# A graph network's two narrow layers: TensorE's products ahead of its turning back, and ScalarE's lift of the means moved behind its result rows

## The chip, the cores and the metric

The kernel runs on one core of a Trainium2 chip. A core has five engines with a queue of instructions each: TensorE (PE: matrix products and transposes), VectorE (DVE), ScalarE (ACT), GpSimd (POOL: here it issues the gathers) and SyncE (SP: here it issues the other DMAs). Every engine works through its own queue in order and waits on semaphores that others raise. The metric is the device time of one execution in microseconds (us); lower is better.

## What is computed

Inputs are 100000 nodes with 128 features and 50000 edges (`src`, `dst`), sorted by `dst`. Four graph layers follow one another, each with a residual and a layer norm. Two of them matter here, the second (a mean over neighbours) and the third (dot-product attention):

```python
def _layernorm(x, axis=-1, eps=1e-05):
    m = jnp.mean(x, axis=axis, keepdims=True)
    v = jnp.var(x, axis=axis, keepdims=True)
    return (x - m) / jnp.sqrt(v + eps)
...
# L1: mean over neighbours
neigh_mean = neigh_sum / jnp.maximum(deg, 1.0)[:, None]
out = node_feats @ W_self.T + b_self + (neigh_mean @ W_neigh.T + b_neigh)
return jax.nn.relu(out)
...
# L2: dot-product attention
scores = jnp.sum(q_n[src] * k_n[dst], axis=-1) * scale
alpha = e / denom[dst]                       # e: softmax over the edges of one dst
h_agg = jax.ops.segment_sum(alpha[:, None] * msg_n[src], dst, num_segments=n)
return h @ WS_w.T + WS_b + h_agg
...
x = _layernorm(x + _L1_gnn_ref(...), axis=-1)
x = _layernorm(x + _L2_gnn_ref(...), axis=-1)
```

The first layer is a similar mean with batch norm, the fourth a stack of five attention layers.

## The kernel before

The edges lie in 128 partitions and 392 columns, `GT` = 4 columns to a batch: `NB` = 98 batches of 512 edges, and `CB` = 7 batches to a chunk, so `NK` = 14 chunks. Nodes that receive an edge are worked on in this edge order; all other nodes were done before in a dense stage. The function `norm_layer(kind)` does one layer of this part. It is called twice, `norm_layer("mean")` and then `norm_layer("att")`; five calls of `edge_layer` follow, which the change leaves alone.

In `norm_layer` each engine has a loop over `b` of `NB + 6` rounds, in which it works at several batches at once, each at another stage (the number in brackets is the batch):

- POOL gathers rows of neighbours by indirect DMA, 4 to a batch in the mean layer (L2060), and 8 in the attention layer (L2060 and L2065, 56 to a chunk). The ring holds two chunks: a gather for batch b waits until batch b - 14 is used (`e_used`, raised at L2354).
- DVE: `lift_own(b-1)` copies turned own rows to `w_b` (L2367); `step`/`close` sum up the neighbours of the four columns (L2343, L2359); `invert(b-3)`; `stats(b-2)` (L2373) takes the layer norm's statistics from what PE's `add_own(b-2)` left in PSUM; `shift(b-3)` (L2397) then finishes the factors of batch b-3 (`e_fac`); `aggregate(b-2)` (L2381); `take_out(b-5)` (L2413, in attention L2420 and L2421). In the attention layer `score_a` of the next chunk stands behind `shift` of every seventh round (L2299 and on); it waits for that chunk's gathers.
- ACT: `root(b-3)` (L2237), `mean(b)` scales the sums to means `y_b` (L2216), `bias(b-1)` writes `h_b` (L2231), `lift(b)` copies turned means from PSUM to `yt_b` (L2224, `e_yt`), `scale(b-3)` normalizes the result rows into `eo` (L2246, `e_nrm`), and `lift_out(b-4)` copies turned result rows to `z_b` (L2255, `e_zt`).
- PE: `turn_out(b-4)` turns result rows (L2154), `product_out(b-5)` multiplies them by the next layer's weights (L2169 in the mean layer, L2167 in attention), `product(b-1)` makes the wide products of means and own rows (L2132, L2133), `add_own(b-2)` adds the residual and turns `h_b` back (L2142, L2144), `turn_own(b)` turns own rows (L2123), and `turn(b)` turns the means (L2111).

The order on each engine is the order in which the loop calls these functions. These waits tie the engines together: `lift(b)` waits for `turn(b)`; `product(b)` waits for `lift(b)` and `lift_own(b)`; `bias(b)` waits for `product(b)`; `stats(b)` waits for `add_own(b)`; `scale(b)` waits for `shift(b)`; `turn_out(b)` waits for `scale(b)` and for `lift_out(b-1)`, which frees its PSUM bank; `lift_out(b)` waits for `turn_out(b)`; `take_out(b)` waits for `product_out(b)`.

Of the kernel before, what the change touches and what calls it, by code (L numbers as in the profile page):

```python
# [74 lines left out]
def gnn(nc, t, out):  # L75
# [7 lines left out]
    NB = COLS // GT  # L83
# [12 lines left out]
    with ctx, nc.allow_non_contiguous_dma(reason="single columns of weights and of edge lists"):  # L96
# [1925 lines left out]
        def norm_layer(kind):  # L2022
# [20 lines left out]
            def width(b):  # L2043
                return GT if b < NB else 1

            def own_rows(b):

                if b == NB:
                    return hfix[:, 0:D].unsqueeze(1)
                return h_own[:, b % HE]  # L2050

            with nc.Block() as block:
# [51 lines left out]
                def _(pe):  # L2104
                    def turn(b):
                        n = width(b)
                        pe.wait_ge(e_y.h, e_y.at(b + 1))
                        if b >= 1:
                            pe.wait_ge(e_yt.h, e_yt.at(b))
                        for j in range(n):  # L2110
                            mm = pe.transpose(bank[0][:, j * D:(j + 1) * D], y_b[:, b % 3, j, :], ident[:, :])  # L2111
                        mm.then_inc(e_t.h, 1)
# [13 lines left out]
                    def product(b):  # L2126
                        n = width(b)
                        pe.wait_ge(e_yt.h, e_yt.at(b + 1))
                        pe.wait_ge(e_ot.h, e_ot.at(b + 1))
                        if b >= 1:  # L2130
                            pe.wait_ge(e_w.h, e_w.at(b))
                        pe.matmul(bank[2][:, 0:n * D], wa, yt_b[:, b % 3, 0:n * D], start=True, stop=False)  # L2132
                        pe.matmul(bank[2][:, 0:n * D], ws, w_b[:, b % 3, 0:n * D], start=False, stop=True).then_inc(e_mm.h, 1)  # L2133

                    def add_own(b):

                        n = width(b)
                        pe.wait_ge(e_w.h, e_w.at(b + 1))
                        if b >= 2:
                            pe.wait_ge(e_nrm.h, e_nrm.at(b - 1))  # L2140
                        o = pair[0][:, b % 2 * GT * D:b % 2 * GT * D + n * D]
                        pe.matmul(o, ident[:, :], own_rows(b).rearrange("p j d -> p (j d)"), start=True, stop=False)  # L2142
                        for j in range(n):
                            mm = pe.matmul(o[:, j * D:(j + 1) * D], h_b[:, b % 3, j * D:(j + 1) * D], ident[:, :],  # L2144
                                           start=False, stop=j == n - 1)
                        mm.then_inc(e_back.h, 1)

                    def turn_out(b):
                        n = width(b)
                        pe.wait_ge(e_nrm.h, e_nrm.at(b + 1))  # L2150
                        if b >= 1:
                            pe.wait_ge(e_zt.h, e_zt.at(b))
                        for j in range(n):
                            mm = pe.transpose(bank[3][:, j * D:(j + 1) * D], eo[:, b % 4, j, 0:D], ident[:, :])  # L2154
                        mm.then_inc(e_tz.h, 1)
# [14 lines left out]
                        mm.then_inc(e_out.h, 1)  # L2170

                    for b in range(NB + 6):
                        if 0 <= b - 4 < NB:
                            turn_out(b - 4)
                        if 0 <= b - 5 < NB:
                            product_out(b - 5)
                        if 0 <= b - 1 < NB:
                            product(b - 1)
                        if 0 <= b - 2 < NB:
                            add_own(b - 2)  # L2180
                        if b < NB:
                            turn_own(b)
                            turn(b)
# [16 lines left out]
                @block.scalar  # L2200
                def _(act):
                    def exps(k):
                        act.wait_ge(e_score.h, e_score.at(k + 1))
                        act.activation(x_all[:, 0:2, CN * k:CN * (k + 1)], e_all[:, 0:2, :], ACT.Exp).then_inc(e_exp.h, 1)

                    def mean(b):

                        act.wait_ge(e_st.h, e_st.at(b + 1))
                        if att:
                            act.wait_ge(e_sa.h, e_sa.at(b // CB + 1))  # L2210
                        if b >= 3:
                            act.wait_ge(e_t.h, e_t.at(b - 2))
                        for j in range(GT):
                            c = GT * b + j
                            f = sc_all[:, c:c + 1] if att else inv_cnt[:, c:c + 1]
                            ins = act.activation(y_b[:, b % 3, j, :], st_b[:, b % 4, j, :], ACT.Identity, scale=f)  # L2216
                        ins.then_inc(e_y.h, 1)

                    def lift(b):
                        n = width(b)  # L2220
                        act.wait_ge(e_t.h, e_t.at(b + 1))
                        if b >= 3:
                            act.wait_ge(e_mm.h, e_mm.at(b - 2))
                        act.copy(yt_b[:, b % 3, 0:n * D], bank[0][:, 0:n * D]).then_inc(e_yt.h, 1)  # L2224

                    def bias(b):
                        n = width(b)
                        act.wait_ge(e_mm.h, e_mm.at(b + 1))
                        if b >= 3:
                            act.wait_ge(e_back.h, e_back.at(b - 2))  # L2230
                        act.activation(h_b[:, b % 3, 0:n * D], bank[2][:, 0:n * D], func,  # L2231
                                       bias=norm_c[:, k_bias:k_bias + 1]).then_inc(e_w.h, 1)

                    def root(b):
                        n = width(b)
                        act.wait_ge(e_var.h, e_var.at(b + 1))
                        act.activation(sd4[:, b % 2, 0:n], mv4[:, b % 2, 0:n, 1], ACT.Sqrt).then_inc(e_std.h, 1)  # L2237

                    def scale(b):
                        n = width(b)  # L2240
                        act.wait_ge(e_fac.h, e_fac.at(b + 1))
                        if b >= 4:
                            act.wait_ge(e_put[b % 4].h, e_put[b % 4].at(16 * (b // 4)))
                        for j in range(n):
                            o = pair[0][:, b % 2 * GT * D + j * D:b % 2 * GT * D + (j + 1) * D]
                            ins = act.activation(eo[:, b % 4, j, 0:D], o, ACT.Identity, bias=mv4[:, b % 2, j, 0:1],  # L2246
                                                 scale=mv4[:, b % 2, j, 1:2])
                        ins.then_inc(e_nrm.h, 1)

                    def lift_out(b):  # L2250
                        n = width(b)
                        act.wait_ge(e_tz.h, e_tz.at(b + 1))
                        if b >= 2:
                            act.wait_ge(e_out.h, e_out.at(b - 1))
                        act.copy(z_b[:, b % 2, 0:n * D], bank[3][:, 0:n * D]).then_inc(e_zt.h, 1)  # L2255

                    if att:
                        exps(0)
                    for b in range(NB + 6):
                        if att and b % CB == 4 and b // CB + 1 < NK:  # L2260
                            exps(b // CB + 1)
                        if 0 <= b - 3 < NB:
                            root(b - 3)
                        if b < NB:
                            mean(b)
                        if 0 <= b - 1 < NB:
                            bias(b - 1)
                        if b < NB:
                            lift(b)
                        if 0 <= b - 3 < NB:  # L2270
                            scale(b - 3)
                        if 0 <= b - 4 < NB:
                            lift_out(b - 4)
                    if att:
                        act.wait_ge(t_d2a.h, t_d2a.at(1))
                        act.activation(wqt[:, :], wq[:, :], ACT.Exp)
                        act.activation(fx[:, 6:8], fx[:, 4:6], ACT.Exp).then_inc(t_a2d.h, 1)
                        act.wait_ge(t_a2d.h, t_a2d.at(1))
                        act.sem_inc(t_a2p.h, 1)
                    lift(NB)  # L2280
                    bias(NB)
                    root(NB)
                    scale(NB)
                    lift_out(NB)
# [771 lines left out]
```

## Time and profile before

| | us |
|---|---|
| median of 3 runs | 13769.23 |
| lowest and highest | 13764.95, 13772.83 |
| profiled execution, its own time | 13808.33 |
| its span | 13806.0 |

| of the span | share |
|---|---|
| PE busy | 65% |
| DVE busy | 66% |
| ACT busy | 47% |
| POOL busy | 52% |

| stretch of the span | us |
|---|---|
| mean layer, first to last `mean` instruction | 7820.1 to 8780.8 |
| attention layer, first gather to last `take_out` copy of the loop | 8826.9 to 10061.9 |

No engine is busy all through. The profile's page gives shares over the whole span; what bounds the two layers is to be read in stretches of their own. The trace also gives the clock that the throttle granted to TensorE (PEclk), as a share of full speed; it has two levels, 1.2 and 2.4 GHz.

### The profile page before, as it was taken

To read this page: it belongs to the slowest core of one execution; us is meant where nothing else is said; L and a number is where in the kernel's file an instruction comes from. 1 tells how busy PE (TensorE), PEld (TensorE's weight loads), DVE (VectorE), ACT (ScalarE), POOL (GpSimd) and SP (SyncE) were. 2 spreads that over 40 slices of the span, in tenths; PEclk is the share of its full clock that TensorE was granted. 3 is DMA by queue.
4 is the path that set the end of the run, shared out by engine and by line. 5 is a ranking of instruction groups with operands and counts; after the bars stand their busy time and mean duration, and the time that the engine had idled before them with its cause. 6 is when DMAs were issued, how large, how long until landed. Compare 5 with 4: busy or idle time off the path is not lost. (4 is left out here: it accounts for less than half of the span.)

```text
span 13806.0 us, 184949 instructions
## 1 busy us (share of the span) xinstructions
PE 8959.7 (65%) x49289; PEld 6778.8 (49%) x49289; DVE 9086.0 (66%) x29960; ACT 6512.5 (47%) x15432; POOL 7155.3 (52%) x6481
## 2 busy tenths in 40 slices
PE   5663056666667779999999777466644556565830
PEld 5662046656665557777777555344433333333410
DVE  7883268878875567777777544355567768677840
ACT  4441035545546656666666444244445444443333
POOL 7774776656640012222222333376466757575657
PEclk9996577878879999999999888777878889887765
DMA  5552245544548854444444333233245556564632
GB/s 179 187 188 100 83 151 164 162 138 162 163 133 263 261 184 154 155 154 155 154 155 153 121 105 105 74 95 94 77 140 185 165 148 177 147 174 144 176 112 81
DMA packets 1073915, 2042.83 MB, mean 148 GB/s; under 512 B 179270, under 2 KB 338342, under 8 KB 1069182
## 3 DMA queue, kind: packets, MB, share of 16 engines
q1 hardware_dynamic: 891148, 1679.54, 36.6%
q0 software_dynamic: 175680, 347.00, 10.0%
q8 instruction: 422, 6.91, 0.2%
q14 instruction: 599, 4.91, 0.1%
q10 hardware_dynamic: 6066, 4.48, 0.1%
HBM read 1063.76 MB, written 982.31 MB: 148 GB/s over the span
## 5 line engine op out<-in xcount | busy, mean ns | idle before, releaser
L2555 POOL DMA_INDIRECT grows<-gat_tab,new_i x1568 | 1737.3, 1108 | 845.3 <-issue 503.4
L2060 POOL DMA_INDIRECT grows<-tab_y,new_i x784 | 765.3, 976 | 858.0 <-DVEq L2354 465.4
L1567 POOL TENSOR_TENSOR res<-y,norm_rows 128x512 f32<-128x512 f32 x196 | 248.5, 1268 | 1605.6 <-ACT y L1759 1605.6
L2655 PE MATMUL pair<-turn_w,h_b 128*128 128x130 f32 x3144 | 505.5, 310 | 700.7 <-DVE h_b L2834 631.5
L1801 DVE SCALAR_TENSOR_TENSOR hl<-wt 128x512 f32<-128x512 f32 x588 | 525.1, 893 | 585.2 <-ACT wt L1735 585.2
L1759 ACT ACTIVATE y<-uo,mvs 128x128 f32<-128x128 f32 x1568 | 646.9, 485 | 551.8 <-DVE mvs L1869 551.7
L444 POOL TENSOR_TENSOR acc_p<-acc_p,s_out 128x512 f32<-128x512 f32 x392 | 593.1, 1513 | 521.9 <-DVE s_out L847 516.0
L565 PE MATMUL bank<-sage_r,s_ht 128*128 128x128 f32 x4704 | 689.3, 293 | 258.6 <-DVE s_out L847 124.8
L1567 POOL TENSOR_TENSOR res<-yin,norm_rows 128x512 f32<-128x512 f32 x196 | 332.3, 1696 | 999.9 <-DMA yin<-tab_y 997.0
L575 PE MATMUL bank<-ident,s_y 128*128 128x128 f32 x1179 | 269.0, 368 | 887.9 <-ACT s_y L669 886.4
L2373 DVE BATCH_NORM_STATS2 st6e<-pair 128x6 f32<-128x128 f32 x786 | 175.4, 286 | 999.0 <-PE pair L2144 999.0
L2655 PEld LDWEIGHTS pair<-turn_w,h_b 128*128 128x128 f32 x3144 | 434.0, 213 | 778.4 <-DVE h_b L2834 688.1
L648 ACT ACTIVATE s_ht<-bank,bn_col 128x512 f32<-128x512 f32 x392 | 304.6, 777 | 1005.8 <-PE bank L557 1003.4
L565 PEld LDWEIGHTS bank<-sage_r,s_ht 128*128 128x128 f32 x4704 | 619.2, 205 | 325.5 <-issue 258.6
L2817 DVE SCALAR_TENSOR_TENSOR y_b<-st_b,sc_all,hsa 128x128 f32<-128x128 f32 x1960 | 676.9, 345 | 139.7 <-ACT hsa L2688 139.5
L1683 PEld LDWEIGHTS pair<-turn_w,hl 128*128 128x128 f32 x4704 | 602.1, 191 | 191.1 <-issue 190.1
L669 ACT ACTIVATE s_y<-s_state,inv_cnt 128x128 f32<-128x128 f32 x1176 | 375.6, 390 | 677.0 <-DVE s_state L769 677.0
L2805 DVE SCALAR_TENSOR_TENSOR st_b<-st_b,x_all,grows 128x128 f32<-128x128 f32 x1960 | 677.2, 346 | 17.6
L2823 DVE SCALAR_TENSOR_TENSOR fixv<-st_b,fixm,fixv 128x128 f32<-128x128 f32 x1960 | 672.4, 343 | 0.0
L2619 PE MATMUL bank<-ident,y_b 128*128 128x128 f32 x1965 | 346.1, 305 | 501.5 <-DVE y_b L2817 489.3
L557 PE MATMUL bank<-ident,s_xin 128*128 128x128 f32 x2352 | 444.4, 323 | 319.7 <-DMA s_xin<-sage_tab 281.6
L2619 PEld LDWEIGHTS bank<-ident,y_b 128*128 128x128 f32 x1965 | 270.7, 158 | 764.7 <-DVE y_b L2817 578.5
(501 smaller groups left out, 30891.0 us busy)
## 6 DMA issues: line engine op xcount, KB each, us to landing
gat_tab<-rows_o SPq DMA_DIRECT2D x776, 260.0 KB, 2.6
gat_tab<-eo SPq DMA_DIRECT2D x392, 260.0 KB, 2.9
spare<-gat_tab SPq DMA_DIRECT2D x392, 260.0 KB
sage_tab<-s_out SPq DMA_DIRECT2D x388, 256.0 KB
spare<-own_x SPq DMA_DIRECT2D x294, 256.0 KB
zin<-sage_tab SPq DMA_DIRECT2D x146, 512.0 KB, 4.5
tab_y<-sk_yo SPq DMA_DIRECT2D x146, 512.0 KB, 7.1
tab_y<-y SPq DMA_DIRECT2D x194, 260.0 KB, 2.3
```

What stands on the lines that cost most here:

```text
L444: pool.tensor_tensor(acc_p[0:m], acc_p[0:m], outd[0:m, q % DR, :, 0:D], ALU.add).then_inc(d_summed.h, 1)
L565: mm = pe.matmul(O_D[:, j * D:(j + 1) * D], s_ht[:, q % 2, j * D:(j + 1) * D], wr, start=True, stop=True)
L1567: pool.tensor_tensor(res[k][:, q % RES[k]], a, bc(b, GT), ALU.add).then_inc(d_res[k].h, 1)
L1683: mm = pe.matmul(o[:, at:at + W], a[:, k * D:(k + 1) * D], turn_w[:, l, :], start=True, stop=True)
L1759: ins = act.activation(o[:, q % 3, j, 0:D], uo[k][:, q % 2, j, :], ACT.Identity, bias=mvs[:, n % 2, k, j, 0:1], scale=mvs[:, n % 2, k, j, ...
L2060: pool.indirect_dma_start(out=arow[:, c % ring, :], out_offset=None, in_=src_tab[:, :], in_offset=bass.IndirectOffsetOnAxis(ap=new_i[:, c: ...
L2555: pool.indirect_dma_start(out=grows[:, c % ring, :], out_offset=None, in_=tab[:, :], in_offset=bass.IndirectOffsetOnAxis(ap=new_i[:, c:c + ...
L2619: mm = pe.transpose(bank[b % 2][:, j * D:(j + 1) * D], y_b[:, b % 3, j, :], ident[:, :])
L2655: mm = pe.matmul(pair[0][:, at:at + W], h_b[:, b % 4, j * D:(j + 1) * D], turn_w[:, L, :], start=True, stop=True)
L2805: done["c", c] = go.mark(dve.scalar_tensor_tensor(st_b[:, b % 4, j, :], before, x_all[:, 0, c:c + 1], grows[:, c % ring, 0:D], ALU.mult, A ...
L2817: ins = dve.scalar_tensor_tensor(y_b[:, b % 3, j, :], s, sc_all[:, c:c + 1], hsa[:, b % 3, j, :], ALU.mult, ALU.add)
L2823: done["f"] = go.mark(dve.scalar_tensor_tensor(fixv[:, :], s, fixm[:, c:c + 1], fixv[:, :], ALU.mult, ALU.add))
```

## The change

In the loop of PE, the two wide steps come first in a round, and the turning of result rows with their product behind them. In the loop of ACT, the result rows are scaled and copied before the turned means are lifted. Nothing is added or removed, and no wait is changed.

```diff
@@ PE
                     for b in range(NB + 6):
+                        if 0 <= b - 1 < NB:
+                            product(b - 1)
+                        if 0 <= b - 2 < NB:
+                            add_own(b - 2)
                         if 0 <= b - 4 < NB:
                             turn_out(b - 4)
                         if 0 <= b - 5 < NB:
                             product_out(b - 5)
-                        if 0 <= b - 1 < NB:
-                            product(b - 1)
-                        if 0 <= b - 2 < NB:
-                            add_own(b - 2)
                         if b < NB:
                             turn_own(b)
                             turn(b)
@@ ACT
                             mean(b)
                         if 0 <= b - 1 < NB:
                             bias(b - 1)
-                        if b < NB:
-                            lift(b)
                         if 0 <= b - 3 < NB:
                             scale(b - 3)
                         if 0 <= b - 4 < NB:
                             lift_out(b - 4)
+                        if b < NB:
+                            lift(b)
```

PE's queue in the middle of the mean layer, one round from the turned means to the next ones, before (a name behind the arrow is what is read; `bank` and `pair` are PSUM):

```order
L2111 MATMUL bank0<-ident,y_b 128x128 x4
L2154 MATMUL bank3<-ident,eo 128x128 x4
L2169 MATMUL pair1<-key_w,z_b 128x129 x4
L2132 MATMUL bank2<-yt_b,mean_w 128x512
L2133 MATMUL bank2<-w_b,mean_w 128x512
L2142 MATMUL pair0<-own_room,ident 128x512
L2144 MATMUL pair0<-ident,h_b 128x128 x4
L2123 MATMUL bank1<-ident,own_room 128x128 x4
L2111 MATMUL bank0<-ident,y_b 128x128 x4
```

The same stretch of PE's queue after:

```order
L2111 MATMUL bank0<-ident,y_b 128x128 x4
L2132 MATMUL bank2<-yt_b,mean_w 128x512
L2133 MATMUL bank2<-w_b,mean_w 128x512
L2142 MATMUL pair0<-own_room,ident 128x512
L2144 MATMUL pair0<-ident,h_b 128x128 x4
L2154 MATMUL bank3<-ident,eo 128x128 x4
L2169 MATMUL pair1<-key_w,z_b 128x129 x4
L2123 MATMUL bank1<-ident,own_room 128x128 x4
L2111 MATMUL bank0<-ident,y_b 128x128 x4
```

`turn_out` (L2154) and `product_out` (L2169) moved behind the four wide instructions; the turned means are now followed at once by the product that reads them.

ACT's queue in the middle of the mean layer, one round, before:

```order
L2216 ACTIVATE y_b<-st_b,inv_cnt 128x128 x4
L2231 ACTIVATE h_b<-bank2,norm_c 128x512
L2224 COPY yt_b<-bank0 128x512
L2246 ACTIVATE eo<-pair0,mv4 128x128 x4
L2255 COPY z_b<-bank3 128x512
L2237 ACTIVATE sd4<-mv4 128x4
```

The same round of ACT's queue after:

```order
L2216 ACTIVATE y_b<-st_b,inv_cnt 128x128 x4
L2231 ACTIVATE h_b<-bank2,norm_c 128x512
L2246 ACTIVATE eo<-pair0,mv4 128x128 x4
L2255 COPY z_b<-bank3 128x512
L2224 COPY yt_b<-bank0 128x512
L2237 ACTIVATE sd4<-mv4 128x4
```

The lift (L2224) went from the third place of the round to the place behind `lift_out` (L2255). The queues of DVE, POOL and SP are the same in both kernels.

## Rows read from the trace of the kernel before

**Rows 1.** Windows: stretch, us, busy us of each engine (instructions), clock, DMA share, GB/s

```profile
7820.10:8780.80 960.70, 708.32 (x3225) 488.74 (x3226) 454.61 (x2010) 433.72 (x1148) 355.16 (x362) 0.84 0.33 101
...
9210.70:9924.40 713.70, 486.58 (x2140) 320.43 (x2138) 400.37 (x1635) 309.01 (x778) 466.66 (x481) 0.80 0.34 92
9924.40:10062.00 137.60, 94.60 (x420) 63.17 (x420) 65.50 (x297) 59.54 (x150) 0.00 (x0) 0.79 0.12 39
```

**Rows 2.** Timeline, PE, mean layer: start us, us, instruction, count, idle before it

```profile
8201.93 0.63 PE L2154 MATMUL bank<-ident,eo 128*128 128x128 f32 x4 [2.65 <-ACT z_b L2255]
8202.40 1.81 PE L2169 MATMUL pair<-key_w,z_b 128*128 128x129 f32 x8
8204.00 1.91 PE L2132 MATMUL bank<-yt_b,mean_w 128*128 128x512 f32 x2
...
8207.54 1.05 PE L2144 MATMUL pair<-ident,h_b 128*128 128x128 f32 x8
...
8208.87 0.60 PE L2111 MATMUL bank<-ident,y_b 128*128 128x128 f32 x4
8212.11 0.63 PE L2154 MATMUL bank<-ident,eo 128*128 128x128 f32 x4 [2.65 <-ACT z_b L2255]
```

**Rows 3.** Timeline, ACT, the same round

```profile
8209.50 0.59 ACT L2224 COPY yt_b<-bank 128x512 f32<-128x512 f32 x1 [1.94 <-PE bank L2111]
8209.98 1.51 ACT L2246 ACTIVATE eo<-pair,mv 128x128 f32<-128x128 f32 x4
8211.36 0.60 ACT L2255 COPY z_b<-bank 128x512 f32<-128x512 f32 x1
```

**Rows 4.** Timeline, DVE, the same round

```profile
8208.63 0.89 DVE L2373 BATCH_NORM_STATS2 st6e<-pair 128x6 f32<-128x128 f32 x4 [5.44 <-PE pair L2144]
...
8209.44 0.15 DVE L2397 SCALAR_TENSOR_TENSOR mv<-mv 128x4 f32<-128x4 f32 x1
...
8209.85 0.66 DVE L2413 TENSOR_TENSOR spare<-pair,key_b 128x516 f32<-128x516 f32 x1
...
8210.50 0.68 DVE L2367 COPY w_b<-bank 128x512 f32<-128x512 f32 x1
```

**Rows 5.** Timeline, PE, an early round at the full clock

```profile
7828.63 1.13 PE L2132 MATMUL bank<-yt_b,mean_w 128*128 128x512 f32 x2 [0.67 <-ACT yt_b L2224]
...
7831.31 1.05 PE L2144 MATMUL pair<-ident,h_b 128*128 128x128 f32 x8
7832.20 0.60 PE L2123 MATMUL bank<-ident,own_room 128*128 128x128 f32 x4
```

**Rows 6.** Line L2216 (the means): count, shortest/median/longest ns, first and last start

```profile
L2216 ACT ACTIVATE y_b<-st_b,inv_cnt x392: 384/386/403, 7820.1 to 8780.8; 128x128 f32<-128x128 f32 x196
L2216 ACT ACTIVATE y_b<-st_b,sc_all x392: 384/386/403, 8911.2 to 10029.1; 128x128 f32<-128x128 f32 x196
```

**Rows 7.** Groups by line, POOL, 8826 to 9926 us: busy, mean ns, idle before

```profile
L2060 POOL DMA_INDIRECT grows<-tab_y,new_i x392 | 381.1, 972 | 367.0 <-POOLq L2052 175.2 <-issue 114.3 <-DVEq L2354 77.5
L2065 POOL DMA_INDIRECT spare<-own_u,last_i x392 | 377.0, 962 | 119.5 <-issue 119.5
```

**Rows 8.** Timeline, DVE: the last chunk's scores begin, and the last of them

```profile
9924.40 1.41 DVE L2299 TENSOR_TENSOR hsa<-grows,spare 128x512 f32<-128x512 f32 x2
...
9933.88 0.19 DVE L2310 TENSOR_TENSOR e_all<-z,m_all 128x28 f32<-128x28 f32 x1
```

**Rows 9.** Windows, a stretch of the dense stage before the two layers

```profile
4800.00:4900.00 100.00, 76.76 (x464) 56.94 (x463) 59.82 (x352) 61.59 (x152) 0.00 (x0) 1.00 0.82 263
```

**Rows 10.** Timeline, PE, attention layer: a round that begins after idle time

```profile
9408.39 0.63 PE L2154 MATMUL bank<-ident,eo 128*128 128x128 f32 x4 [2.65 <-ACT z_b L2255]
...
9409.67 1.10 PE L2132 MATMUL bank<-yt_b,att_w 128*128 128x512 f32 x2
```

**Rows 11.** Timeline, PE, end of the attention layer, clock at half

```profile
10049.35 1.91 PE L2144 MATMUL pair<-ident,h_b 128*128 128x128 f32 x8
```

**Rows 12.** Page, part 5: the gathers of the later layers

```profile
L2555 POOL DMA_INDIRECT grows<-gat_tab,new_i x1568 | 1737.3, 1108 | 845.3 <-issue 503.4
```

## The prediction

> **What bounds the kernel now.** The change touches two layers only, so I read them in stretches of their own, beginning with the windows [rows 1]: in the mean layer PE is busy 708 of 960.7 us, DVE 455, ACT 434, and no engine comes near its limit. The clock granted to TensorE is 0.84 there. So the time is set by a chain that goes round between engines, and the timeline of one round shows it. PE stands still for 2.65 us before `turn_out` and waits for ACT's `z_b` copy [rows 2]. ACT in turn had waited for PE's last transposes of that round: lift, scale and `lift_out` follow one another from 8209.50 to 8211.96 [rows 3], and PE begins again at 8212.11. PE's whole round (8201.93 to 8209.47) and three steps of ACT stand one behind the other: 7.54 + 0.03 + 2.46 + 0.15 = 10.18 us. DVE waits 5.44 us of a round for PE's `add_own` [rows 4]. The means are made from 7820.1 to 8780.8 [rows 6], that is 97 rounds of 9.90 us on average, since some rounds run at the full clock. In the attention layer the same chain stands, and the gathers come near it: from 8826.9 to 9896.3 us POOL was held up by batches not yet used for only 77.5 us [rows 7].
>
> **The new round, step by step.** On PE the turned means are now followed by their product. What has to come one after the other in a round is this, at the full clock:
>
> - From the start of `product` to the end of `add_own`: 7831.31 + 1.05 - 7828.63 = 3.73 us [rows 5].
> - DVE's `stats` and `shift`: from the end of L2144 at 8208.59 to the end of L2397 at 8209.59, 1.00 us [rows 2, 4].
> - ACT: 0.03 to start (as the lift did behind PE, 8209.47 to 8209.50), `scale` 1.38 to the start of the next step, `lift_out` some 0.48 (as the lift before it, of equal width), and now behind both the lift itself, 0.59: 2.48 us [rows 3].
> - From the lift to PE's `product`: 0.05 to 0.15 us; 0.15 is what PE needed behind `z_b` [rows 2, 3], and I take 0.1.
>
> The sum is 7.3 us. The other paths are shorter. PE's own work is 3.57 for the wide steps (7828.63 to 7832.20) and, from the spacing of 0.11 us between passes, 0.47 for `turn_out`, 0.89 for `product_out` (eight passes like L2144) and 0.44 for each of the two turns [rows 2, 5]: 5.8 us, so PE idles 1.5 us of a round, where it idled 2.65. PE would be through with `turn` 2.4 us behind `add_own`, while ACT is free for the lift 2.9 us behind it, so the move of the lift costs about 0.6 us: with PE's move alone the round would be 5.8 + 0.16 + 0.03 + 0.59 + 0.1 = 6.7. DVE's path (`product_out` end, `take_out`, `lift_own`, then `product`) is 3.57 + 0.47 + 0.89 + 0.2, then 1.33 from L2413's start to L2367's end [rows 4], then 0.15: 6.6 us. The four gathers of a round in the mean layer take 4 x (0.97 + 0.30) = 5.1 us [rows 7] and stay beside it. The DMAs on SP keep their place; each buffer of `eo` has more than a round between its store and its reuse, and the core would move 101 x 9.9 / 7.3 = 137 GB/s, where the dense stage moved 263 [rows 1, 9].
>
> The clock decides whether 7.3 holds. A round now keeps PE busy 80% of the time with gaps of 1.5 us; in a dense stretch 77% busy the granted clock was 1.00 [rows 9], and one gap of 2.65 us in the attention layer left the following `product` at full speed, 1.10 for L2132 against 1.91 in the mean layer's round [rows 2, 10]. I take the full clock. The Trainium skill, "TensorE: Matmul & The Clock Gate", Part 4: PE-mode transpose, says that a transpose doesn't count as work for the clock gate in the way a matrix product does. By that rule the new round would be quiet not for 1.5 us but for 2.4, with the two turns; that result is the first rival below.
>
> **Mean layer.** 960.7 - 97 x 7.3 = 253 us; its first three rounds have no result rows to scale yet and will be some 1.3 us shorter each, so I count 257. Six more rounds run the pipeline empty, and there each round falls by some 1.3 us: 8. Together 265 us.
>
> **Attention layer.** Without `score_a` a round would be the same 7.3 us, a chunk 7 x 7.3 and one `score_a` with its exponentials, some 10 us [rows 8]: 61 us. But the gathers of a chunk need more. All 784 took 381.1 + 377.0 busy and 114.3 + 119.5 between them: 991.9 us, or 70.9 a chunk [rows 7]. So the gathers become the bound. With the 77.5 us of waiting gone they end at 9818.8 on the old time axis; I add 4 us for somewhat longer gathers beside a busier DVE and 1.7 for landing, and the last chunk's scores, at 9924.4 before [rows 8], begin at 9824.5: 100 us. Behind them no gather is left: 137.6 us before [rows 1], now 9.6 for the scores, 10 x 7.3, and 26 for the emptying: 109, a gain of 29. Together 129 us. Most of what this layer's rounds gain is thus not to be had: a fall of 2.9 us in each of 97 rounds would have promised some 280.
>
> **Sum.** 265 + 129 = 394 us. The profiled execution took 13808.3 us (span 13806.0), which gives 13414. The median of the runs is 39 us lower, 13769.2, and on that scale the forecast is **13375 us**. The five layers behind run the same instructions and only start earlier.
>
> **Rivals.**
>
> - *The clock falls in every round.* In the old round the fall costs the wide steps 4.59 against 3.73 us and `product_out` 1.60 against 0.89, 1.6 in all [rows 2, 5]. In the new round all of it could fall into the wide steps: about 1.7, so 9.0 us. The mean layer then gains 257 - 165 + 3 = 95, an attention chunk needs 63 + 10 = 73, a little more than its gathers (gain about 80), and the tail gives 12: some 190 us, 13580. For it: this kernel's clock falls behind gaps of 2.65 us. Against: rows 9 and 10. That transposes are left out is the rule of the page named above; no row here sets them apart. Chance 0.08.
> - *The gathers slow down in a denser layer.* The later layers' gathers take 1.108 us busy [rows 12], with 0.30 between 1.41. At that price 784 take 1105 us, more than the 1069 of now, and the attention layer keeps only its tail: 265 + 29 - 35, and part of the way there as likely: 13475 to 13510. Against: POOL's mean is 0.97 with DVE 56% busy [rows 1, 7]. Chance 0.06.
> - *Slower: PE never leaves the lower clock.* At half clock one wide instruction takes 1.71 (8204.00 to 8205.71, the next), L2144 1.7 without its drain [rows 2, 11]; wide steps 3 x 1.71 (L2142 as the others) + 1.7 = 6.8, the other groups twice 2.24, 4.5, then the lift and its waits 0.9: 12.2 us. The mean layer would lose 97 x (12.2 - 9.9) = 223, an attention chunk would take 95 us against 79.3 (713.7 us for nine chunks, rows 1), some 200 for the layer: 14200. It decides from the point where a mean-layer round is over 9.9 us, that is where PE spends (9.9 - 7.3) / (12.2 - 7.3) = half of the time at the lower level; before, 0.84 means a third. For it: half of the new round's path is wide PE work, and this price falls on it fully. Against: the share of busy time rises. Chance 0.03.
> - *No gain*: a wait I read as needless is not, and another step takes its place at 10 us. DVE, ACT and POOL have no such work. Chance 0.03.
>
> **How the numbers follow.** The forecast as it stands has 0.80. A round of 7.1 or 7.6 instead of 7.3 moves the mean layer by 20 to 30 us, and the gathers' 4 us may be 0 or 15: 13340 to 13425. The range is drawn to 13335 to 13510 and takes in the slower gathers; the clock rival, the slower one and the one without gain are left out. A measurement of this kernel can tell about 0.2% (28 us) from no change. Faster by more than that: forecast and the first two rivals, 0.94; within it 0.03; slower 0.03.
>
> **What would show it.** The time between means (L2216) in the mean layer near 7.3 us; PE's idle time there in front of L2132, ended by ACT's `yt_b`, 1.5 us; the clock at 0.95 or more; the idle time of `scale` (L2246) ended by DVE's L2397. In the attention layer POOL's idle time behind L2354 gone, scores waiting for the gathers, 71 us from chunk to chunk. Wrong would be a clock near 0.84, or a chunk near 79 us.

## The result and the profile after

| | before | after |
|---|---|---|
| median of 4 runs, us | 13770.4 | 13362.7 |
| lowest and highest | 13764.95, 13772.83 | 13344.33, 13370.86 |
| profiled execution: own time, span | 13808.3, 13806.0 | 13364.99, 13362.6 |

The ratio is 0.9703 with a 95% interval of 0.9686 to 0.9719: faster by 407.7 us, 3.0%. The forecast was 13375.

I read the two layers first, in windows like those of [rows 1]: the mean layer, seven chunks in the middle of the attention layer, and its end with the last chunks. Columns: stretch, us, busy us (instructions) of PE, PEld, DVE, ACT, POOL, granted clock, DMA share, GB/s.

```profile
7828.80:8529.30 700.50, 568.63 (x3219) 406.19 (x3220) 465.07 (x2010) 423.00 (x1149) 345.13 (x362) 0.99 0.46 138
8950.00:9449.00 499.00, 319.17 (x1672) 218.10 (x1672) 319.61 (x1277) 239.95 (x614) 378.89 (x395) 0.84 0.38 105
9449.00:9680.00 231.00, 157.99 (x834) 110.84 (x834) 138.53 (x594) 112.80 (x292) 83.12 (x87) 0.84 0.26 75
```

The mean layer takes 700.5 us for the same means instead of 960.7 [rows 1], with nearly the same instruction counts. PE is busy 81% of it instead of 74%, for 140 us less, and the clock is 0.99 instead of 0.84. In the attention layer the clock stays at 0.84: there another thing sets the pace.

The means' line, count, shortest/median/longest ns, first and last start, beside [rows 6]:

```profile
L2216 ACT ACTIVATE y_b<-st_b,inv_cnt x392: 384/386/404, 7828.8 to 8529.3; 128x128 f32<-128x128 f32 x196
L2216 ACT ACTIVATE y_b<-st_b,sc_all x392: 384/386/403, 8650.0 to 9643.6; 128x128 f32<-128x128 f32 x196
```

97 rounds of 7.22 us, where they were 9.90. In steady state the spacing is 7.28, as PE's timeline of one round shows (start us, us, instruction, count, idle time before it and what ended it):

```profile
8199.74 1.13 PE L2132 MATMUL bank<-yt_b,mean_w 128*128 128x512 f32 x2 [1.34 <-ACT yt_b L2224]
...
8202.42 1.05 PE L2144 MATMUL pair<-ident,h_b 128*128 128x128 f32 x8
8203.31 0.60 PE L2154 MATMUL bank<-ident,eo 128*128 128x128 f32 x4
8203.75 1.06 PE L2169 MATMUL pair<-key_w,z_b 128*128 128x129 f32 x8
8204.64 0.60 PE L2123 MATMUL bank<-ident,own_room 128*128 128x128 f32 x4
8205.08 0.60 PE L2111 MATMUL bank<-ident,y_b 128*128 128x128 f32 x4
8207.02 1.13 PE L2132 MATMUL bank<-yt_b,mean_w 128*128 128x512 f32 x2 [1.34 <-ACT yt_b L2224]
```

PE no longer waits for `z_b` [rows 2] but for `yt_b`, for 1.34 us instead of 2.65, and L2169 takes 1.06 instead of 1.81: that is the clock. The rest of the ring in DVE's timeline, for [rows 4], and in ACT's, for [rows 3]:

```profile
8203.51 0.89 DVE L2373 BATCH_NORM_STATS2 st6e<-pair 128x6 f32<-128x128 f32 x4 [2.40 <-PE pair L2144]
8204.32 0.15 DVE L2397 SCALAR_TENSOR_TENSOR mv<-mv 128x4 f32<-128x4 f32 x1
```

```profile
8204.50 1.50 ACT L2246 ACTIVATE eo<-pair,mv 128x128 f32<-128x128 f32 x4 [1.85 <-DVE mv L2397]
8205.89 0.59 ACT L2255 COPY z_b<-bank 128x512 f32<-128x512 f32 x1
8206.35 0.62 ACT L2224 COPY yt_b<-bank 128x512 f32<-128x512 f32 x1
```

Read round the ring: PE 8199.74 to 8203.47, DVE to 8204.47, ACT's scale from 8204.50, `lift_out` from 8205.89, lift from 8206.35 to 8206.97, PE again at 8207.02. The waits from 7820 to 8520 us, nearly the whole mean layer, say the same (who waited for whom: us in total, times, longest):

```profile
DVE st6e L2373 <- PE pair L2144: 225.0, 94, 3.0
ACT eo L2246 <- DVE mv L2397: 172.1, 93, 2.1
...
PE bank L2132 <- ACT yt_b L2224: 127.9, 95, 2.2
```

In the attention layer the gathers took over. POOL's groups by line over the layer, for [rows 7] (busy us, mean ns, idle before by cause), then DVE's timeline at the last chunk's scores, for [rows 8], then the row of the later layers' gathers, for [rows 12]:

```profile
L2060 POOL DMA_INDIRECT grows<-tab_y,new_i x392 | 380.4, 970 | 248.6 <-POOLq L2052 129.4 <-issue 118.3 <-DVEq L2354 0.9
L2065 POOL DMA_INDIRECT spare<-own_u,last_i x392 | 373.7, 953 | 119.5 <-issue 119.5
```

```profile
9560.07 1.42 DVE L2299 TENSOR_TENSOR hsa<-grows,spare 128x512 f32<-128x512 f32 x2 [7.30 <-DMA spare<-own_u,last_i]
```

```profile
L2555 POOL DMA_INDIRECT grows<-gat_tab,new_i x1568 | 1705.3, 1088 | 828.9 <-issue 505.8
```

POOL's wait for used batches fell from 77.5 us to 0.9, and the scores, which waited for nothing before, now stand 7.30 us for a gather.

**Where the 408 us lie.** On the axis of the two profiled executions: the span of the means 260.2; last mean to first attention gather 46.1 against 36.3, 9.8; first attention gather to the last chunk's scores 1097.5 against 994.4, 103.1; scores to the last copy of `take_out` (L2421) 137.5 against 109.1, 28.4. Together 401.5. The profiled spans differ by more, 443.4: the mean layer began 8.7 us later in the one of after, and the five layers behind took 3744 us in the profiled execution of before and 3693 in the other, with the same instructions and the gathers at 1108 against 1088 ns. Run e6 below says which of the two was unusual.

### The profile page after: what moved, and what is told of

Same layout as the page of the kernel before. It is cut to its first block and busy times, and to the rows that moved or that the text cites. A ratio compares the mean times of both kernels' runs of the same rounds, so it can differ in the third digit from the quotient of the medians.

```text
span 13362.6 us, 184949 instructions
## 1 busy us (share of the span) xinstructions
PE 8693.3 (65%) x49289; PEld 6642.5 (50%) x49289; DVE 9108.5 (68%) x29960; ACT 6493.5 (49%) x15432; POOL 7112.5 (53%) x6481
## 5 line engine op out<-in xcount | busy, mean ns | idle before, releaser
L2555 POOL DMA_INDIRECT grows<-gat_tab,new_i x1568 | 1705.3, 1088 | 828.9 <-issue 505.8
L575 PEld LDWEIGHTS bank<-ident,s_y 128*128 128x128 f32 x1179 | 172.9, 183 | 962.0 <-ACT s_y L669 959.4
```

Of the source, the lines that this page charges most:

```text
L2555: pool.indirect_dma_start(out=grows[:, c % ring, :], out_offset=None, in_=tab[:, :], in_offset=bass.IndirectOffsetOnAxis(ap=new_i[:, c:c + ...
```

## The experiments

Theory: a ring PE, DVE, ACT, PE of 7.3 us set the mean layer's round (before, one of 10.2), part of the old one was the fallen clock, and the attention layer is bound by its gathers. The rivals: only one half of the change matters; the clock is a companion and not a cost; the attention layer's chunk is a ring too. In the short diffs the surroundings are left out. Beside these runs the kernel before was timed again, and the ratios are to that: its median was 13763.2 for e1 to e4, 13764.1 for e5 to e7 and 13750.6 for e8 and e9, so a difference between the medians of two kernels that were not timed together is uncertain by up to some 20 us.

**e1: the PE part alone.** The change against the kernel before:

```diff
-turn_out(b - 4); product_out(b - 5)
 product(b - 1); add_own(b - 2)
+turn_out(b - 4); product_out(b - 5)
 turn_own(b); turn(b)
```

> PE's half of the change alone; ACT lifts the means before it scales, as in the kernel before. Chain theory: a mean-layer round is then PE's own 5.8 us and the way over the lift, 0.9: 6.7 us, where the full change showed 7.28. So the mean layer's means span some 97 x 6.7 = 650 us (700.5 with the full change), the attention layer keeps its gathers as bound and gains only in its tail, 6: some 60 us less than the changed kernel, 13300 us. Rival (the two halves need each other: without the later lift the result rows come too late for the turning, so that PE waits in front of it): not below the changed kernel, 13360 to 13560.

Measured: 13308.2 (13303.3 to 13311.8), ratio 0.9669 (0.9653 to 0.9685). The means' line, window, and PE's and ACT's timelines in the mean layer:

```profile
L2216 ACT ACTIVATE y_b<-st_b,inv_cnt x392: 385/421/430, 7834.2 to 8471.5; 128x128 f32<-128x128 f32 x196
```

```profile
7900.00:8400.00 500.00, 449.24 (x2567) 322.03 (x2568) 373.37 (x1585) 327.10 (x912) 296.54 (x311) 1.00 0.54 162
```

```profile
8204.32 1.12 PE L2132 MATMUL bank<-yt_b,mean_w 128*128 128x512 f32 x2 [0.68 <-ACT yt_b L2224]
```

```profile
8203.68 0.59 ACT L2224 COPY yt_b<-bank 128x512 f32<-128x512 f32 x1 [2.30 <-PE bank L2111]
```

In the changed kernel PE had finished turning and the lift came late, behind ACT's other work; here ACT is free and the lift waits 2.30 us for PE's turn. The round is 6.57 us on average (637.3 us for the means), and the attention layer's means take 996.3, as in the changed kernel (993.6). So PE's move alone gives more than the whole change, and ACT's move on top of it costs some 50 us (54.5 between the medians; 63.2 in the span of the mean layer's means).

**e2: the ACT part alone**, on the kernel before:

```diff
-lift(b)
 scale(b - 3); lift_out(b - 4)
+lift(b)
```

> ACT's half of the change alone; PE turns result rows first, as in the kernel before. Chain theory: PE's round still begins behind lift_out, but scale no longer waits for the lift, it waits for DVE's shift: 6.66 us from turn_out to the end of add_own, then 1.03 + 1.38 + 0.60 + 0.15, 9.8 us instead of 10.18. Mean layer 35 us less, a little more if the clock falls less often, attention layer 35 to 80 less: 13655 to 13700 us. Rival (the lift's place carries most of the gain): near the changed kernel, 13400 to 13500.

Measured: 13638.5 (13622.9 to 13650.5), ratio 0.9913 (0.9897 to 0.9930); means in 893.5 us, 9.21 a round. That is more gain than expected. The window, and the timeline of PE, show why:

```profile
7900.00:8400.00 500.00, 377.93 (x1804) 263.75 (x1802) 252.59 (x1122) 241.62 (x640) 215.16 (x219) 0.86 0.37 113
```

```profile
8203.06 0.63 PE L2154 MATMUL bank<-ident,eo 128*128 128x128 f32 x4 [2.28 <-ACT z_b L2255]
...
8204.42 1.02 PE L2132 MATMUL bank<-yt_b,mean_w 128*128 128x512 f32 x2
...
8211.20 0.99 PE L2154 MATMUL bank<-ident,eo 128*128 128x128 f32 x4 [2.28 <-ACT z_b L2255]
8211.99 1.92 PE L2169 MATMUL pair<-key_w,z_b 128*128 128x129 f32 x8
8213.71 1.53 PE L2132 MATMUL bank<-yt_b,mean_w 128*128 128x512 f32 x2
...
8221.00 0.63 PE L2154 MATMUL bank<-ident,eo 128*128 128x128 f32 x4 [2.28 <-ACT z_b L2255]
```

The same idle time of 2.28 us stands before each round, yet one keeps the clock and lasts 8.14 us, and the next lacks it for a while (L2169 1.92 instead of 1.06) and lasts 9.80. From 7900 to 8400 us each round of 8.14 is followed by three or four of 9.8. My expectation had the fallen clock in nearly all of them. The attention layer of the kernel before shows such neighbours too: the round of [rows 10], with L2132 at 1.10 us, stands behind this one, which began after the same 2.65 us:

```profile
9398.36 2.05 PE L2132 MATMUL bank<-yt_b,att_w 128*128 128x512 f32 x2
```

**e3: DVE finishes the factors ahead of the next statistics**, on the changed kernel:

```diff
-stats(b - 2)
 shift(b - 3)
+stats(b - 2)
```

> The changed kernel with one more move: DVE does shift(b-3), which ACT's scale waits for, ahead of stats(b-2), which waits for PE's add_own. Chain theory: in the changed kernel 1.0 us of a round is this wait; without it scale and lift_out run beside PE and the lift waits only for turn: 6.7 us a round, means of the mean layer over some 650 us, 13300 us in all, as with PE's half alone. Rival (ACT's order, with lift_out waiting for turn_out, holds the round by itself): 7.2 us a round, within 10 us of the changed kernel, 13363.

Measured: 13295.9 (13290.9 to 13300.6), ratio 0.9662 (0.9646 to 0.9678); means in 637.8 us, 6.58 a round. The ACT timeline:

```profile
8204.86 1.49 ACT L2246 ACTIVATE eo<-pair,mv 128x128 f32<-128x128 f32 x4
8206.23 0.59 ACT L2255 COPY z_b<-bank 128x512 f32<-128x512 f32 x1
8207.35 0.59 ACT L2224 COPY yt_b<-bank 128x512 f32<-128x512 f32 x1 [0.53 <-PE bank L2111]
```

`scale` waits for DVE no more, and the round falls by 0.64 us until the lift waits for PE, as in e1. So the 1.0 us of DVE was a part of the ring, and the wait named at `scale` the right one. The round gains less than 1.0 us, since the lift's wait for PE takes over.

**e4: nothing moved, the clock held up.** The kernel before, with products behind each turn whose result nobody reads:

```diff
 turn(b)
+if b >= 1: pe.wait_ge(e_w.h, e_w.at(b))
+for _ in range(8):
+    pe.matmul(bank[2][:, 0:P], ident[:, :], ones[:, :], start=True, stop=True)
```

> The kernel before with eight products of 128x128 more in each round, behind turn, written to a PSUM bank that the next product clears and read by nobody: 1.75 us of work in PE's gap of 2.65 us. No other order changes. If the clock's falls are part of what the old order cost: granted clock near 1.0 in the mean layer, a round of 3.57 + 0.47 + 0.89 + 0.88 + 0.16 + 0.03 + 2.46 + 0.15 = 8.6 us, means over 835 us instead of 961, the attention layer 80 to 100 us less: 13540 us, so that half of the measured gain would be the clock's. Rival (the gain is that of the shorter chain, the clock only follows): 13770 us or slower.

Measured: 13496.7 (13492.6 to 13514.3), ratio 0.9812 (0.9795 to 0.9828). Window, PE's timeline (L2187 are the added ones), and the means' line (here L2220) in both layers:

```profile
7900.00:8400.00 500.00, 449.43 (x2935) 355.47 (x2936) 277.11 (x1229) 265.67 (x703) 236.25 (x240) 1.00 0.41 126
```

```profile
8204.07 1.95 PE L2187 MATMUL bank<-ones,ident 128*128 128x128 f32 x16
8206.89 0.63 PE L2154 MATMUL bank<-ident,eo 128*128 128x128 f32 x4 [0.87 <-ACT z_b L2259]
...
8208.25 1.02 PE L2132 MATMUL bank<-yt_b,mean_w 128*128 128x512 f32 x2
```

```profile
L2220 ACT ACTIVATE y_b<-st_b,inv_cnt x392: 384/386/404, 7826.8 to 8643.0; 128x128 f32<-128x128 f32 x196
L2220 ACT ACTIVATE y_b<-st_b,sc_all x392: 384/386/403, 8767.8 to 9768.7; 128x128 f32<-128x128 f32 x196
```

More work on PE made the kernel 267 us faster, 65% of what the change gives (I had expected half), with the order untouched. The means take 816.2 us instead of 960.7, so 144.5 of the mean layer's 260 us were the clock's, and what is left to the shorter ring at the full clock is 816.2 - 700.5 = 116. Each round from 7900 to 8400 us takes 8.51 or 8.52 us; the kernel before had two rounds of 8.51 in that stretch (from 8091.86 and 8395.66), and all others took 10.0 to 10.2. In the attention layer the means fall from 1117.9 to 1000.9 us by the clock alone, nearly to the changed kernel's 993.6, where the gathers end the fall.

**e8 and e9: the same filler where it should do little, and where it should do much.** e8 is the changed kernel with four such products to a round, e9 is e2 with eight.

> The changed kernel with four unread products of 128x128 (0.9 us) in PE's gap of 1.34 us, the counterpart of the run that filled the gap of the kernel before. The granted clock in the changed mean layer is 0.99 already and its attention layer waits for gathers: if that reading is right there is nothing left for the clock to give but some 5 us in the rounds without gathers, 13350 to 13365 us. Rival (the attention layer's clock of 0.83 costs time there): 40 us or more below the changed kernel, 13320 us.

> ACT's half of the change alone, with the eight unread products in PE's gap. Without them its rounds in the mean layer were of two lengths, 8.14 us (clock up) and 9.8 us (clock fallen behind the gap of 2.28 us), 9.21 on average. If the clock made the difference, all rounds take 8.14 to 8.2 us: means over 97 x 8.15 = 790 us instead of 893.5, the attention layer falls to the pace of its gathers, some 55 us less: 13480 us. Rival (the longer rounds come from something else, such as DMA or PSUM waits): 13600 us and more.

Measured: e8 13358.3 (13355.8 to 13363.2), ratio 0.9714 (0.9697 to 0.9730), means in 699.3 us: nothing is left for the clock to give in the changed kernel's mean layer. e9 13453.6 (13447.4 to 13464.0), ratio 0.9784 (0.9767 to 0.9800), 185 us below e2; its round is 8.05 us on average against 9.21, and from 7900 to 8400 us every round takes 8.13 to 8.15, as e2's rounds at the full clock did. In windows, e8 then e9:

```profile
7900.00:8400.00 500.00, 469.50 (x2884) 357.52 (x2885) 332.75 (x1443) 302.74 (x823) 271.78 (x286) 1.00 0.49 147
```

```profile
7900.00:8400.00 500.00, 469.68 (x3078) 372.14 (x3076) 292.03 (x1296) 278.67 (x738) 250.74 (x254) 1.00 0.43 131
```

**e5 and e6: fewer gathers in the attention layer**, on the changed kernel and on the one before. From the third chunk on the second gather of a column (L2065) is left out, with the wait for it, so those rows are stale and the scores wrong.

```diff
-if att:
+if att and k < 2:
     pool.indirect_dma_start(out=brow[:, c % ring, :], ..., in_=own_u[:, :], ...)
```

> The changed kernel, whose attention layer leaves out the second gather (key rows, L2065) from the third chunk on: the scores of twelve chunks are made from rows that are already there, so POOL issues four gathers to a batch there instead of eight. If the gathers are the bound of the changed attention layer (70.9 us a chunk), a chunk falls to seven rounds of 7.3 us and one score step with its exponentials, about 10: 61 us; 12 x 9.9 = 119 us less: 13245 us. Rival (a chunk of 71 us is what the engines need, the gathers only end together with them): 13340 to 13363 us.

> The same gathers left out of the kernel before, as the control to the run beside it. There a chunk takes 79.3 us and the gathers waited for the batches, so leaving them out should give nothing by itself: 13750 to 13770 us. Rival (fewer gathers also relieve DVE or the DMA engines, whatever the order): 50 us or more below, 13710 us.

Measured: e5 13265.5 (13251.1 to 13276.9), ratio 0.9639 (0.9623 to 0.9655), 97 us below the changed kernel and 20 above my 13245. e6 13754.1 (13744.5 to 13764.1), ratio 0.9993 (0.9983 to 1.0002). The last operation of the scores, one to a chunk, in before, after, e5 and e6:

```profile
L2310 DVE TENSOR_TENSOR e_all<-z,m_all x14: 186/188/189, 8907.7 to 9933.9; 128x28 f32<-128x28 f32 x14
```

```profile
L2310 DVE TENSOR_TENSOR e_all<-z,m_all x14: 186/187/189, 8646.4 to 9569.6; 128x28 f32<-128x28 f32 x14
```

```profile
L2310 DVE TENSOR_TENSOR e_all<-z,m_all x14: 186/186/189, 8645.3 to 9475.5; 128x28 f32<-128x28 f32 x14
```

```profile
L2310 DVE TENSOR_TENSOR e_all<-z,m_all x14: 186/186/189, 8908.4 to 9934.9; 128x28 f32<-128x28 f32 x14
```

Over 13 chunks that is 78.9, 71.0, 63.9 and 79.0 us. The gathers thus bound the changed kernel's attention layer and did not bound the one before, where leaving out half of them from the third chunk on gave nothing. The 63.9 of e5 has in it the first chunk, which still had all its gathers and took 71.3; the other twelve take 63.2 on average, and that is not the 61 that I expected. PE's timeline of e5 has the difference:

```profile
9114.32 1.12 PE L2132 MATMUL bank<-yt_b,att_w 128*128 128x512 f32 x2 [1.39 <-ACT yt_b L2224]
...
9121.59 1.67 PE L2132 MATMUL bank<-yt_b,att_w 128*128 128x512 f32 x2 [1.39 <-ACT yt_b L2224]
...
9130.57 1.12 PE L2132 MATMUL bank<-yt_b,att_w 128*128 128x512 f32 x2 [1.39 <-ACT yt_b L2224]
...
9160.63 2.05 PE L2132 MATMUL bank<-yt_b,att_w 128*128 128x512 f32 x2 [9.61 <-issue]
```

Once a chunk PE stands for 9.61 us beside the scores, and the round behind it begins at half clock (from 9098.06 in the chunk shown, 8.98 us instead of 7.28); so does one more (from 9121.59, 8.98 us too). The chunk from 9098.06 to 9160.63 is 62.6 us: five rounds of 7.28, two of 8.98, and 8.2 for the scores beyond a round's own idle time. So the clock costs 3.4 us of a chunk, and the scores cost less than the 10 that I had.

e6 settles a side question too. Its attention layer ends where that of before did (last L2421 at 10062.9, before 10061.9), with the gathers of the later layers at 1088 ns and its span at 13743.0, 63 us below the profiled execution of before. So it was that one execution whose later layers were long, and nothing here shows that the changed kernel makes them short. Why its gathers took 1108 ns stays open.

**e7: the three orders together**, against the changed kernel. From e1 and e3: the lift back ahead of `scale`, `shift` ahead of `stats`, `lift_own(b)` at the end of DVE's own round, and on PE both wide steps, the turns, and `product_out` last, where it covers the lift:

```diff
 # PE
 product(b - 1); add_own(b - 2); turn_out(b - 4)
-product_out(b - 5)
 turn_own(b); turn(b)
+product_out(b - 5)
 # ACT
+lift(b)
 scale(b - 3); lift_out(b - 4)
-lift(b)
 # DVE
-lift_own(b - 1)
 ...
-stats(b - 2)
 shift(b - 3)
+stats(b - 2)
 ...
+lift_own(b)
 take_out(b - 5)
```

> All of the orders that the chain theory asks for: PE does product, add_own, turn_out, turn_own, turn, and product_out last, so that the lift runs beside product_out; ACT lifts ahead of scale as in the kernel before; DVE does shift ahead of stats, and lift_own(b) at the end of round b, ahead of take_out, not after it in the next round. Chain theory: nothing waits in a ring any more and PE's own 5.8 us set the round, means of the mean layer over 97 x 5.85 = 567 us; the attention layer keeps its gathers: some 75 us below the best run so far, 13220 us. Rival (gathers of 5.1 us a round, or DMA traffic at 176 GB/s, hold the mean layer near 6.5 us): 13290 us.

Measured: 13184.7 (13178.6 to 13192.0), ratio 0.9576 (0.9560 to 0.9592): 178 us below the changed kernel, 35 below my 13220, and the fastest that I ran. Window and PE's timeline:

```profile
7900.00:8400.00 500.00, 497.02 (x2965) 372.78 (x2964) 429.12 (x1815) 385.03 (x1042) 292.01 (x306) 1.00 0.59 177
```

```profile
8201.40 1.06 PE L2169 MATMUL pair<-key_w,z_b 128*128 128x129 f32 x8
8202.29 1.07 PE L2132 MATMUL bank<-yt_b,mean_w 128*128 128x512 f32 x2
```

PE is busy 497 of 500 us with no idle time before L2132: the mean layer's round is PE's own work, 5.73 us. The attention layer gained only 16.6 us more (means in 977.0), held by its gathers: its chunks take 70.6 to 71.2 us.

## The prediction, point by point

- **What bounded the kernel before:** a ring through PE and ACT. Held: with PE's order alone changed, the wait at `z_b` is gone and the mean layer falls to 637.3 us. One reading was off: that rounds took 9.90 us on average and not 10.18 is mostly the work of the short first rounds (5.3 to 7.1 us from `turn` to `turn` for the first four), and only in small part that of rounds at the full clock, two in the 500 us from 7900 on.
- **The round of 7.3 us:** held, at 7.28. The terms were 3.73, 1.00, 2.48 and 0.1, and the timelines above give 3.73, 1.00, 0.03 + 1.39 + 0.46 + 0.62 = 2.50, and 0.05. e3 shows that DVE's term belongs to the ring.
- **PE's own work of 5.8 and its idle 1.5 us:** 5.94 and 1.34. The mis-sized term is the last group, `turn`: I counted it by its spacing, 0.44, but the lift needs its end, which is 0.60 behind its start. Nothing in the round hung on it. With PE's move alone I had 6.7; e1 has 5.93 and an idle time of 0.68, a steady round of 6.61, and 6.57 on average.
- **The cost of ACT's move, 0.6 us a round:** held, though the 2.4 us from the end of `add_own` to the end of `turn` are 2.21 in the trace (8203.47 to 8205.68); 2.9 less 2.2 is the 0.67 by which the steady rounds differ (7.28 and 6.61), where 2.9 less 2.4 would be 0.5. On average e1 and the changed kernel differ by 0.65 a round in the mean layer; in the attention layer, behind the gathers, by nothing.
- **The clock:** 0.99 in the mean layer, forecast 0.95 or more. The first rival, a fall in every round and 9.0 us, did not come. But one of my two grounds against it was weak: the round of [rows 10] shows that a round can keep the clock behind 2.65 us, and its neighbours lost it behind the same idle time. In e2 2.28 us were enough to lose it in most rounds. That rounds with 1.3 to 1.5 us would keep it is shown by no row that the prediction names, so here the forecast had some luck. The Trainium skill ("TensorE: Matmul & The Clock Gate", Part 4: PE-mode transpose) says that transposes do not count as busy time for the clock as other matmuls do. By that, 2.38 us of each new round are quiet (8204.64 to 8207.02), and they did not cost the clock; in e2 the turns lie beside its 2.28 us in the same way, and most rounds lost it. With the turns counted or left out these kernels stand in the same order, so the runs here don't tell whether transposes count; that was not tested apart. The prediction gave the price of the fall in an old round (1.6 us; 10.18 against 8.51 is 1.67) but not how much of the gain is the clock's: e4 shows 144.5 of 260 us in the mean layer, and 267 of 408 in all.
- **Mean layer 265:** 270.0 (260.2, and 9.8 in the emptying, for which I had 8; the first rounds saved 5.7 us against 97 x 7.28, for which I had 4, and the steady ones 0.02 each).
- **Attention layer 129:** 131.5. The bound by the gathers held, 103.1 for 100: they took 970 and 953 ns, no longer than before, so the 4 us I added for a busier DVE were not needed. The emptying gave 28.4 for 29. e5 shows the bound by taking it away, and e6 that it was none before.
- **The rival of slower gathers, the slower case and no gain:** none came. GpSimd's gathers kept their length with DVE 64% busy (319.61 of 499 us).
- **The scale:** correcting the forecast by the 39 us between profiled execution and median was right to do, though it was not known then where they lay: the spread sat in layers that the change leaves alone. The sum is 401.5 on the trace and 407.7 on the medians; the 6 us between are within what runs of one kernel differ by.

## What to carry to other kernels

Where several engines hand work round, write the round down as a ring, with start and end of each step, and put first in each queue the step that closes the ring; work that no step of the ring waits for (here `product_out`) then covers the wait. Before a gain per round is multiplied by the rounds, work out which other resource, here the gathers, binds next; and test a change of two halves one half at a time, since one of them may cost (some 50 us here). A few products that nobody reads, placed in TensorE's wait, show in one run how much of a stretch is the clock's.

## What the runs showed of the hardware that I had not expected

- Idle time that comes back each round went with a lower clock in layers where PE was busy three quarters of the time. With 2.65 us in front of each round of some 10, the granted clock was 0.84, and all but a few rounds ran in part at half clock; with 2.28 it was 0.86, and one round of 8.1 us at the full clock stood between three or four of 9.8; with 1.34 or less the mean layer's clock was 0.99 to 1.00. In e2 two neighbouring rounds with the same idle time ran at different levels, so the length of the last gap alone does not tell.
- A round can lose the clock with only a short wait in front of it: in e5 two rounds at full clock lie between the half-clock round behind the 9.61 us and a second one, whose own wait was 1.39 us. What set off the second fall is not shown.
- Eight products more in each round, 1.95 us of PE's time, made the whole kernel 1.9% faster.
